# One weight per tile of edges, bit sets for repeated sources, and centred weights in a graph network kernel

## The edit

Preparation: repeats are found in sets of one bit per source window, joined over spans of 1, 2, 4, ... 32 edges, instead of comparing each edge with 64 earlier ones. `oh_s` and `oh_p` become one weight `picks` of 128 columns (64 for source windows, 64 for places, the place counted in halves of 64), and `goods` and `oh_d` one moving matrix `given` of 60 columns. ScalarE takes the packed values out of PSUM row by row. Four chunks are made at first instead of nine; the late pieces stand one behind each pair instead of behind every second. Update: the layer norm's mean is taken off by weights multiplied with I - 1/128 once; h and x are added by the matmul; ScalarE reads the result twice from PSUM. The update takes 23 and 16 steps instead of 24 and 18.

```diff
-POST_STEPS = (24, 18)
+POST_STEPS = (23, 16)
-EARLY_CHUNKS = 9
+EARLY_CHUNKS = 4
...
-            for b in range(HALO // 4):
-                ...
-                    link(V.tensor_tensor(same[:, 1, :, :], mine, earlier, ALU.is_equal))
-                    link(V.tensor_tensor(same[:, 0, :, :], same[:, 0, :, :], same[:, 1, :, :], ALU.max))
+            link(V.tensor_tensor(bit[:, :], ones_i[:, :].broadcast_to([128, whole]), src_r[:, :], ALU.logical_shift_left))
+            link(V.tensor_tensor(own[:, 1, :], bit[:, :], second[:, :], ALU.bitwise_and))
+            link(V.tensor_tensor(own[:, 0, :], bit[:, :], own[:, 1, :], ALU.bitwise_xor))
+            held, reach, now = own, 1, 0
+            while reach < HALO:
+                here = within[now][:, reach:]
+                masked = V.tensor_tensor(back[:, :, reach:], held[:, :, 0:whole - reach],
+                                here.rearrange("p (o k) -> p o k", o=1).broadcast_to([128, 2, whole - reach]), ALU.bitwise_and)
+                ...
+                link(masked)
+                link(V.tensor_tensor(seen[:, :, reach:], held[:, :, reach:], back[:, :, reach:], ALU.bitwise_or))
+                held, reach = seen, 2 * reach
...
 # VectorE, pair(i)
-                V.tensor_tensor(oh_d[:, q, :, 0:n], rep[:, 0:SPAN, 0:n], spread_cols(rel1[:, now], SPAN), ALU.is_equal)
-                V.tensor_tensor(oh_p[:, q, :, 0:n], rep[:, :, 0:n], spread_cols(place[:, now], 128), ALU.is_equal)
+                if 2 * i % PACK == 0:
+                    for j in range(HALVES):
+                        last = V.tensor_scalar(in_half[:, j, 0:m], lt[:, at], float(j), None, ALU.is_equal)
+                    for v, of in enumerate((s1, sl, rel1)):
+                        V.tensor_tensor(to[:, :, v, :], in_half[:, :, 0:m], spread_cols(of[:, at], HALVES), ALU.mult)
+                V.tensor_tensor(given[:, 2 * i // PACK % 2, GOODS:GOODS + SPAN, col:col + n], rep[:, 0:SPAN, 0:n],
+                                spread_cols(rel1[:, now], SPAN), ALU.is_equal)
+                V.tensor_tensor(picks[:, q, 64:128, 0:n], rep[:, :, 0:n], spread_cols(place[:, now], 64), ALU.is_equal)
...
 # TensorE, pair(i)
-                        last = mm(pack_ps[:, k % 2, to:to + CAP_TILES * 3], oh_p[:, q, :, first_j + j],
-                                  goods[:, k % 2, :, :, col:col + 1].rearrange("p t v o -> p (t v o)"),
-                        last = mm(t_ps[:, r % 4, 0:SPAN], oh_s[:, q, :, first_j + j], oh_d[:, q, :, first_j + j],
+                        last = mm(row_ps[:, r % 6, 0:GOODS + SPAN], picks[:, q, :, (r % 2) * ROW_TILES + j],
+                                  given[:, r // PACK % 2, :, col:col + 1].rearrange("p v o -> p (v o)"),
...
-                if i % 2 and left:
+                if left:
                     late_piece(*left.pop(0))
...
 # ScalarE, beside the pairs
+            def take_row(r):
+                act.wait_ge(row_ready, r + 1)
+                go(packed[0:64, k % 2, e:e + CAP_TILES, :], halves[:, :, 0, :], ACT.Copy)
+                go(packed[64:128, k % 2, e:e + CAP_TILES, :], halves[:, :, 1, :], ACT.Copy).then_inc(row_packed, 1)
...
 # VectorE, post
-                    dve.wait_ge(upd_ready, n + 1)
-                    V.scalar_tensor_tensor(u_s[:, 0:w], post_ps[:, 0:w], bu, hc[:, 0:w], ALU.add, ALU.add).then_inc(u_ready, 1)
-                V.tensor_tensor(dev[:, 0:w], u_s[:, 0:w], mean[:, 0:w], ALU.subtract).then_inc(dev_ready, 1)
 # TensorE, post
-                    mm(post_ps[:, 0:w], averager[:, :], u_s[:, 0:w], start=True, stop=True).then_inc(mean_ready, 1)
+                    mm(post_ps[:, 0:w], w_out[:, :], h_new[:, (NC + n) % 2, 0:w], start=True, stop=False)
+                    mm(post_ps[:, 0:w], center[:, :], xc[:, 0:w], start=False, stop=True).then_inc(proj_ready, 1)
 # ScalarE, post
-                go(sq[:, 0:w], dev[:, 0:w], ACT.Square).then_inc(sq_ready, 1)
+                go(dev[:, 0:w], post_ps[:, 0:w], ACT.Identity, bias=bias).then_inc(dev_ready, 1)
+                go(sq[:, 0:w], post_ps[:, 0:w], ACT.Square, bias=bias).then_inc(sq_ready, 1)
```

More of the change, by code:

```diff
@@ L13 @@
 SEG = 45
+PACK = 10
+HALVES = 2 * CAP_TILES
+GOODS = 3 * HALVES
 GROUP_S = 4
@@ L219, in build @@
         src_r = sb("src_r", [128, HALO + RUN], i32, rows1)
-        key_i = sb("key_i", [128, HALO + RUN], i32, rows1)
-        key = sb("key", [128, 2, HALO + RUN], bf16, rows1)
-        gap = sb("gap", [128, 2, RUN], fp32, rows1)
+        step_in = sb("step_in", [128, HALO + RUN], i32, rows1)
+        second = sb("second", [128, HALO + RUN], i32, rows1)
+        bit = sb("bit", [128, HALO + RUN], i32, rows1)
+        within = [sb("within", [128, HALO + RUN], i32, rows1), second, step_in]
+        own = sb("own", [128, 2, HALO + RUN], i32, rows1)
+        seen = sb("seen", [128, 2, HALO + RUN], i32, rows1)
         with ExitStack() as counted:
-            rep_i = sb("rep_i", [128, 128, 2 * ROW_TILES], i32, counted)
-        same = sb("same", [128, 2, 4, RUN], bf16, rows1)
+            rep_i = sb("rep_i", [128, 64, 2 * ROW_TILES], i32, counted)
+        back = sb("back", [128, 2, HALO + RUN], i32, rows1)
         rows1.close()
@@ L244, in build @@
         temps.close()
[L245 to L249, removed]
+        given = sb("given", [128, 2, GOODS + SPAN, PACK * ROW_TILES], bf16, tiles1)
+        in_half = sb("in_half", [128, HALVES, PACK * ROW_TILES], bf16, tiles1)
+        picks = sb("picks", [128, 2, 128, 2 * ROW_TILES], bf16, tiles1)
+        packed = sb("packed", [128, 2, SEG * CAP_TILES, 3], fp32, tiles1)
         lrel_b = sb("lrel_b", [128, P.pad_rows * CAP_TILES], bf16, tiles1)
@@ L306, in build @@
             sem(n) for n in ("unfit_found", "unfit_counted", "flag_ready", "base_ready"))
-        pair_ready, t_row_ready, t_row_added, pack_ready, pack_taken, ix_ready = (
-            sem(n) for n in ("pair_ready", "t_row_ready", "t_row_added", "pack_ready", "pack_taken", "ix_ready"))
+        pair_ready, row_ready, t_row_added, row_packed, ix_ready = (
+            sem(n) for n in ("pair_ready", "row_ready", "t_row_added", "row_packed", "ix_ready"))
         lrel_turned, lrel_kept, lrel_stored, t16_ready, t_stored, deg_stored, pro_done = (
@@ L725, in pair @@
                 for r in range(2 * i, min(2 * i + 2, R)):
-                    k, first_j = r // SEG, (r % 2) * ROW_TILES
-                    if r % SEG == 0 and k >= 2:
-                        pe.wait_ge(pack_taken, k - 1)
+                    if r >= 6:
+                        pe.wait_ge(t_row_added, r - 5)
+                        pe.wait_ge(row_packed, r - 5)
                     for j in range(ROW_TILES):
-                        to = (r % SEG) * CAP_TILES * 3
-                        col = (r % SEG) * ROW_TILES + j
-                        last = mm(pack_ps[:, k % 2, to:to + CAP_TILES * 3], oh_p[:, q, :, first_j + j],
-                                  goods[:, k % 2, :, :, col:col + 1].rearrange("p t v o -> p (t v o)"),
+                        col = (r % PACK) * ROW_TILES + j
+                        last = mm(row_ps[:, r % 6, 0:GOODS + SPAN], picks[:, q, :, (r % 2) * ROW_TILES + j],
+                                  given[:, r // PACK % 2, :, col:col + 1].rearrange("p v o -> p (v o)"),
                                   start=(j == 0), stop=(j == ROW_TILES - 1))
[L735 to L739, removed]
-                        last = mm(t_ps[:, r % 4, 0:SPAN], oh_s[:, q, :, first_j + j], oh_d[:, q, :, first_j + j],
-                                  start=(j == 0), stop=(j == ROW_TILES - 1))
-                    last.then_inc(t_row_ready, 1)
+                    last.then_inc(row_ready, 1)
             pe.wait_ge(rep_ready, 1)
@@ L762, in _ @@
             pe.wait_ge(late_in, LATE)
+            pe.wait_ge(center_ready, 1)
+            for layer in range(LAYERS):
+                mm(spare_a[:, 2 * layer * FEAT:(2 * layer + 1) * FEAT], w_uh[:, layer, :], center[:, :], start=True, stop=False)
+                mm(spare_a[:, 2 * layer * FEAT:(2 * layer + 1) * FEAT], center[:, :], center[:, :], start=False, stop=True)
+                mm(spare_a[:, (2 * layer + 1) * FEAT:(2 * layer + 2) * FEAT], w_ua[:, layer, :], center[:, :], start=True, stop=True)
+            mm(spare_b[:, 0:FEAT], w_out[:, :], center[:, :], start=True, stop=True)
+            mm(spare_b[:, FEAT:FEAT + 2 + 4 * LAYERS], center[:, :], cols[:, :], start=True, stop=True).then_inc(weights_made, 1)
             pe.sem_inc(pro_done, 1)
             def var_cols(m, w, out):
+                pe.wait_ge(dev_ready, m + 1)
                 pe.wait_ge(sq_ready, m + 1)
                 for b in range(blocks(w)):
-                    last = mm(out[0:WIN, b:b + 1], sq[:, b * WIN:(b + 1) * WIN], averager[:, 0:1], start=True, stop=True)
+                    last = mm(out[0:WIN, b:b + 1], sq[:, b * WIN:(b + 1) * WIN], mean_col[:, :], start=True, stop=True)
                 last.then_inc(var_ready, 1)
@@ L797, in post @@
```

(132 more changed lines are left out.)

120 lines of the change are left out of this document (55 added, 65 removed).

## The program it belongs to

```python
h = x @ W_enc.T + b_enc                       # 6250 nodes, 128 features
for l in range(2):                            # 206250 edges, sorted by destination
    m = concatenate([h[row], h[col]], axis=-1)
    m = relu(m @ Wm1[l].T + bm1[l])
    m = m @ Wm2[l].T + bm2[l]
    agg = segment_sum(m, col, num_segments=6250)
    upd = concatenate([h, agg], axis=-1) @ Wu[l].T + bu[l]
    h = layer_norm(h + upd, gamma[l], beta[l])
return layernorm(x + h @ W_out.T + b_out, axis=-1)
```

## Baseline

| what | value |
| --- | --- |
| median of three runs (lowest, highest) | 2468.24 us (2465.86, 2474.27) |
| the profiled execution: time, span | 2465.81 us, 2464.0 us |
| busy share of the span: PE, DVE, ACT, POOL | 80%, 86%, 63%, 50% |
| chain that ended last: PE, DVE, issue, ACT | 35%, 33%, 15%, 11% |
| 0 to 145 us: repeats marked on DVE, chunks 0 to 8 on PE and ACT | see the rows below |
| 195 to 505 us, pairs of rows: PE, DVE, ACT busy; granted PE clock | 267.0, 280.6, 18.1 us; 0.50 |
| 505 to 560 us, change to the layers: PE, DVE, ACT busy | 12.2, 19.8, 10.7 us |
| 560 to 1475 us, most of layer 0: PE, DVE, ACT busy; granted PE clock | 779.7, 794.5, 741.3 us; 0.89 |
| 1500 to 2400 us, most of layer 1: PE, DVE, ACT busy; granted PE clock | 735.7, 799.5, 699.1 us; 0.90 |
| 190 to 520 us, PE matmuls of the late chunks (3.5 chunks) | about 44 us |
| 190 us to the end, ACT: `sq` from `dev`, 128x508, x36 | 626 ns each |
| 560 us to the end, PE: the mean by `averager` L800, x48 (two for a chunk) | 26.3 us |

### One profiled run, no edit

How to read it: one execution, slowest core, us unless ns; L and a number is a source line. 1 busy time by engine, 2 the same in 40 slices (tenths; PEclk the granted TensorE clock), 3 DMA queues, 4 the chain that set the end, 5 groups by cost and what they waited for, 6 DMA issues and landing times.

```text
span 2464.0 us, 34402 instructions
## 1 busy us (share of the span) xinstructions
PE 1977.0 (80%) x11206; PEld 1459.1 (59%) x11206; DVE 2125.5 (86%) x2983; ACT 1553.1 (63%) x1538; POOL 1229.8 (50%) x1094
## 2 busy tenths in 40 slices
PE   5839888738888888888888883888888888888887
PEld 3418778726666656566565662665665556665665
DVE  9998899947988998888988871899899998999995
ACT  2310000017888787878878772787788787887773
POOL 2000000027766676667766602777676666777640
PEclk7555555557898898989989885899899998999887
DMA  5411000045666565666655646555555555656541
GB/s 170 137 63 33 26 32 16 1 172 177 179 193 189 176 181 168 187 187 183 182 157 176 180 91 216 167 178 179 168 177 170 159 173 167 179 170 171 166 119 38
DMA packets 209242, 360.51 MB, mean 146 GB/s; under 512 B 83101, under 2 KB 134561, under 8 KB 209057
## 3 DMA queue, kind: packets, MB, share of 16 engines
q1 hardware_dynamic: 128538, 241.89, 31.7%
q0 software_dynamic: 34560, 70.85, 11.8%
q10 hardware_dynamic: 45960, 45.49, 5.4%
HBM read 311.84 MB, written 46.25 MB: 145 GB/s over the span
## 4 chain that ended last, share of the span: by engine, by line
PE 35%; DVE 33%; issue 15%; ACT 11%; ACTq 3%; DMA 2%; DVEq 1%; SPq 1%; POOL 0%; POOLq 0%
PE ps L851 11%; DVE t_sum L1419 6%; DVE d_acc L1443 5%; ACT oh L1091 5%; PE ps L881 5%; DVE d_acc L1430 3%; ACT oh L1093 3%; PE ps L740 3%; DVE same L1194 2%; DVE same L1195 2%; PE ps L854 2%; PE ps L855 2%; PE ps L732 2%; DVE pre L1459 2%; DMA b_win<-b_table 2%
## 5 line engine op out<-in xcount | busy, mean ns | idle before, releaser
L599 POOL DMA_INDIRECT rows<-a_table,src_ix x1080 | 1216.8, 1127 | 1149.5 <-issue 879.9
L851 PE MATMUL ps<-oh,a_win 128*128 128x508 f32 (+1 forms) x2548 | 858.7, 450 | 264.0 <-DVE t_sum L1419 91.6
L851 PEld LDWEIGHTS ps<-oh,a_win 128*128 128x128 f32 x2548 | 480.1, 210 | 471.2 <-issue 158.8
L1091 ACT ACTIVATE oh<-tb,part 128x2032 fp32r<-128x2032 bf16 (+3 forms) x338 | 609.3, 1803 | 112.9 <-issue 38.1
L1093 ACT ACTIVATE oh<-oh,part 128x2032 fp32r<-128x2032 f32 (+3 forms) x338 | 612.9, 1813 | 11.0
L1419 DVE TENSOR_TENSOR t_sum<-ps,bt_c 128x1016 f32<-128x1016 f32 (+3 forms) x442 | 494.8, 1125 | 64.2 <-PE ps L851 63.8
L1443 DVE SCALAR_TENSOR_TENSOR d_acc<-t_sum,d_acc 128x1016 f32<-128x1016 f32 (+2 forms) x416 | 468.8, 1127 | 10.4 <-DVE d_acc L1430 0.5
L881 PEld LDWEIGHTS ps<-oh_e,pre 128*128 128x128 f32 x2160 | 291.1, 209 | 12.7 <-issue 3.5
L881 PE MATMUL ps<-oh_e,pre 128*128 128x42 f32 x2160 | 288.6, 295 | 2.5 <-DVE acc L1472 2.5
L1112 ACT ACTIVATE pre<-pre 128x384 f32<-128x384 f32 x360 | 183.7, 514 | 152.4 <-DVE pre L1459 135.8
L1430 DVE SCALAR_TENSOR_TENSOR d_acc<-ps,d_acc 128x1016 f32<-128x1016 f32 (+1 forms) x208 | 240.1, 1154 | 45.2 <-PE ps L855 38.5
(11 more groups left out here) (169 smaller groups left out, 1884.6 us busy)
## 6 DMA issues: line engine op xcount, KB each, us to landing
tb<-t_dram SPq DMA_DIRECT2D x288, 508.0 KB
lrel_w<-lrel_dram SPq DMA_DIRECT2D x90, 384.0 KB
rows<-a_table,src_ix POOLq DMA_INDIRECT x1080
ap_dram<-a_parts ACTq DMA_DIRECT2D x50, 256.0 KB
a_win<-ap_dram SPq DMA_DIRECT2D x14, 896.0 KB, 16.8
b_win<-b_table SPq DMA_DIRECT2D x360, 31.5 KB
b_table<-b_parts ACTq DMA_DIRECT2D x100, 84.0 KB
a_table<-a_full ACTq DMA_DIRECT2D x50, 128.0 KB, 1.9
```

The source lines that it names most:

```text
L599: pool.indirect_dma_start(out=rows[:, n % ROW_SLOTS, t * FEAT:(t + 1) * FEAT], out_offset=None, in_=a_table[layer][:, :], in_offset=bass.I ...
L851: last = mm(out, a_win[:, s, t, :], oh[:, gg % OH_SLOTS, at:at + w], start=(t == 0), stop=(t == A_PARTS - 1 and not mixed))
L1091: go(made, tb[:, g % TB_SLOTS, 0:n * w], ACT.Abs, bias=part[:, 4:5]).then_inc(apart_ready, 1)
```

## Measured

The edit saved 5.2% of the run time.

The changed kernel takes 2340.66 us (median of four runs, 2333.46 to 2345.45) beside 2467.05 us for the kernel before: a ratio of 0.9476, 95% interval 0.9445 to 0.9506, or 129 us of 2467. The profiled execution took 2344.11 us, its span is 2342.3 us.

A forecast was written before the change was run, and what follows sets the result against it. VectorE was taken to set the pace, TensorE close behind: 2468 less 40 (repeats), 35 (pairs) and 60 (layers) gives 2333, plus some 5 for centring the weights: 2338 us, range 2290 to 2390.

The forecast's parts named there:

- Repeats: Marking repeats before the pairs: bit sets at about 75 us replace 109 us of comparing plus some 7; 40 us saved.
- Pairs: Pair stage: smaller place one-hot takes 58 us off VectorE, but late chunks on TensorE hold it up; 35 us saved.
- five more late chunks at half clock, 63 us, against half the matmuls gone: Pair stage, TensorE: five more late chunks, 12 us each by the table, add 63 us while half the matmuls go.
- Layers: Layer updates: VectorE loses 51 us of work and 40 us of waiting; 60 us of the 91 counted as saved.
- VectorE sets the pace: All three changed places: VectorE was taken to bound the time, with TensorE close behind.
- The strongest objection: ScalarE stands at the update while one-hots wait, and late pieces stretch the pairs: no gain, 2480 us; slower given 0.05.
- The objection's other half: Pair stage: clumped late pieces stretch it by 60 us; no chance of its own, slower overall given 0.05.
- Centring the weights: Before the layers: centring the weights was expected to add some 5 us.

## Review

### Why the prediction was right, and which of its terms were not

The time was forecast at 2338 us and came out at 2341. That the two are so close is partly luck: by the traces the repeats gave 6 us more than forecast, the pairs 15 us less, the layers 6 us less or more by how they are measured, and 5 us that were set aside for centring the weights were not needed. What was right is the direction and the rough share of each part. The ratio to the kernel before is 0.9476, 129 us of 2467. The outcome has two causes of the same size: with the old update put back alone the kernel took 2404 us (ratio 0.9744), so the shorter preparation gives 63 us and the centred update 66. Inside the preparation, by the two traces, marking the repeats with bit sets saves 46.5 us and the merged pairs of rows 20.

- Repeats, forecast 40 us: measured 46.5. VectorE works without a gap in this stage in both traces, so the difference in instruction time is the difference in time. The new set ran in 84.6 us (13.7 to 98.3), where comparing ran from 15.5 to 144.9 us; the operations on 3,454 int32 elements took 3.75 us, 1.09 ns an element, against the 1.13 reckoned with. Two slips of the sum nearly cancelled: the bit sets were put at 75 us with their set-up and took 84.6, and comparing was put at 116 us without its set-up of 13, with which it took 129.4. The chunks made at first had to be cut to four for this: with nine of them kept, VectorE stood 39.2 us at the transposed `dup`, and the kernel was 22 us slower.

- Pairs, forecast 35 us: measured 20.3. The term that was mis-sized is "five more late chunks at half clock, 63 us, against half the matmuls gone". The chunks came as forecast: TensorE was busy with late chunks for 107 us of this stage instead of 44. Half the matmuls are gone, but not half of their time. A pair of rows took TensorE 2.75 us before (start of the first to the end of the last of 36 matmuls) and takes 2.23 us now, because each of the 18 still loads 128 columns of weights and moves 60 columns, where two used to move 9 and 42. That is 0.52 us for each of 90 pairs, 46 us, less than the 62 us that the late chunks brought. So TensorE's busy time in the stage did not fall (281 us before, 284 after), while VectorE's fell from 301 to 259 us and its idle time grew from 33 to 55. TensorE was busy 186 of 200 us in the middle of the stage and VectorE only 162; before the change the two were level there (179 and 177). With five of the late chunks moved ahead the stage fell to 293.6 us, which shows that they held it. The Trainium skill, "TensorE: Matmul & The Clock Gate", section "LDWEIGHTS (loading the stationary operand)", says that loading a weight costs by its number of columns and not by the rows used; the trace agrees: in this stage of the changed kernel a float32 weight of 1 row and 127 columns took 320 ns to load, one of 128 rows and 127 columns 329 ns. So what the change saved here is one of two loads of 128 columns (1620 loads instead of 3240), while the moving columns grew from 51 to 60 in all.

- Layers, forecast 60 us of 91: measured 54 in the profiled spans and 66 in the timed ratios. It was argued that VectorE sets the pace and TensorE is close behind; what was left open is how the 60 come about. Put back one at a time: 72 unneeded VectorE instructions, 51 us busy, cost 22 us; the wait of VectorE for the update's matmul, without any instruction, 18 us; 36 more float32 matmuls in the update's chain, some 43 us busy, 41 us. The change took 40 us of mean matmuls off TensorE and put 14.5 us on for x, so about 25 us of its gain are worked out to come from TensorE. 22, 18 and 25 make 65, beside the measured 66, but each of the three is known to 10 us or so, they were never put back together without the rest, and the one run with both instructions and wait on VectorE does not bear out such adding: 27 us of instructions at 0.4 and 18 us for the wait would make 30 us, and it was 52 us slower. The agreement is an account and in part luck. What fewer update steps (23 and 16 instead of 24 and 18) gave by themselves was not measured. So "VectorE sets the pace" was too simple. The engines hold one another, and the dearest place measured is the update's own chain. The likely reason, argued from the waits and not tested, is that ScalarE stands at its end and with it the one-hots that TensorE needs (ScalarE's wait there rose from 54.5 to 88.1 us with the added matmuls).

- The strongest objection was that ScalarE would stand at the update while one-hots wait. It does stand there, 54.5 us, but with VectorE given the job instead (27 us of instructions) the kernel was 52 us slower: VectorE waited 54.3 us and ScalarE 78.3 us behind it. Before the change ScalarE waited for VectorE anyway, at `sq` and at `h_new`, 35 and 38 us, and at `pre`, 152 us, and these waits shrank (`pre` to 88 us, `h_new` to 0.4 us). The objection's other half, late pieces that stretch the pair stage by 60 us, did not come: VectorE waited 25 us more for TensorE at its additions, and the stage still became 20 us shorter.

- Centring the weights, forecast 5 us: measured nothing. The small matmuls and the six copies ended at 452.5 us, while VectorE was still clearing `acc` (452.3 to 457.6 us); the stage between pairs and layers took 21.5 us before and 21.8 after.

### What to carry to other kernels

When each of several in-order engines is over 70% busy, the price of a microsecond depends on where it stands: here about 1.0 on TensorE inside a chain that another engine waits for, about 0.4 (0.2 to 0.7) on VectorE beside it, and 58 us of bare waiting on VectorE cost 18 us with no work at all. Let the engine that is going to wait anyway take the result out of PSUM, and fold steps between two engines (a mean, a residual) into weights. When matmuls are merged, count the time of the weights that remain and not the number of matmuls (18 instead of 36 took 19% less time here), and when the long stage ahead of a dependency becomes shorter, move the filler work that hid in it: nine chunks instead of four would have cost 22 us.

### What the runs showed of the hardware that had not been expected

The granted clock of a stretch can read 1.00 because its record is missing. In the changed kernel's trace the first clock record starts at 494.4 us, and the page counts a stretch without a record as full speed; so it shows 1.00, that is 2.4 GHz, over the whole preparation. In the run with nine early chunks the record starts at 30.1 us: 1.00 to 40.3 us, then 0.50, that is 1.2 GHz, to 470.4 us. The line of the page that gives the clock in tenths for 40 slices of the span, first of the changed kernel:

```profile
PEclk9999999998999999899898975899889999998997
```

and of the run with nine early chunks:

```profile
PEclk8555555568999899999889975799889999998997
```

The same matmul took the same time in both. Groups by form, TensorE, changed kernel, then nine early chunks, from 131 to 466 us:

```profile
L737 PE MATMUL ps<-given,picks 128*128 128x60 bf16 x1620 | 200.5, 294 | 30.8 <-DVE picks L1336 30.8
L639 PE MATMUL ps<-w_m,h_new 128*127 128x256 f32 x68 | 33.9, 654 | 0.1
```

```profile
L737 PE MATMUL ps<-given,picks 128*128 128x60 bf16 x1620 | 200.8, 294 | 59.9 <-DVE picks L1336 59.9
L639 PE MATMUL ps<-w_m,h_new 128*127 128x256 f32 x35 | 17.5, 652 | 0.9 <-ACT b_parts L966 0.9
```

and of the run with nine early chunks from 30 to 40 us, where 1.00 is on record:

```profile
L639 PE MATMUL ps<-w_m,h_new 128*127 128x256 f32 x5 | 1.6, 409 | 2.2 <-ACT b_parts L966 2.2
```

The float32 matmul took 654 and 652 ns in both preparations, and 409 ns in the ten microseconds recorded at 1.00; in the layers of the changed kernel, at a granted clock of 0.90, it took 412 ns. From these durations the array ran at the lower level in both preparations. The changed kernel's mean clock of 0.92, against 0.82 to 0.83 in its three other executions, went with no shorter time either (2344 us against 2333 to 2345). The Trainium skill, "TensorE: Matmul & The Clock Gate", section "Seeing it yourself", warns that the clock's events in a trace have been seen to be unreliable; this pair of runs agrees, by events that are absent.
